# An SSM scan kernel: part of the scan inputs of steps 19 to 24 made on TensorE

**Profile.** The page is one execution under the profiler, slowest core; times in us unless marked ns, Lnnn a source line. Parts: engine busy times, 40 slices in busy tenths (PEclk is TensorE's granted clock), DMA queues, the critical chain, the costliest instruction groups (busy, mean ns, idle before and its releaser), DMA issues.

```text
span 1757.6 us, 22939 instructions; the slowest of 8 cores (1748.7 to 1757.6 us)
## 1 busy us (share of the span) xinstructions
PE 1372.0 (78%) x7180; PEld 1060.9 (60%) x7180; DVE 1673.7 (95%) x1886; ACT 1328.5 (76%) x2473; POOL 1627.6 (93%) x747
## 2 busy tenths in 40 slices
PE   7998888887777887788878877876666677667768
PEld 6676676675666665666656655654445555455556
DVE  2889999999999999999999999999999999999995
ACT  3788877887767888888888766675556677788776
POOL 0489999999999999999999999999999999999994
PEclk9999999998789999999999988786666778888788
DMA  2665666566556665666656655655555555555551
GB/s 77 178 210 185 199 202 201 172 193 212 173 204 210 195 205 174 211 197 208 203 173 201 207 198 178 200 179 181 183 180 180 193 199 173 178 194 200 184 198 37
DMA packets 102222, 326.32 MB, mean 186 GB/s; under 512 B 36022, under 2 KB 53696, under 8 KB 69332
## 3 DMA queue, kind: packets, MB, share of 16 engines
q1 hardware_dynamic: 99380, 322.58, 56.2%
q10 hardware_dynamic: 2720, 2.27, 0.5%
HBM read 301.75 MB, written 23.07 MB: 185 GB/s over the span
## 4 chain that ended last, share of the span: by engine, by line
POOL 35%; issue 27%; ACT 14%; DVE 12%; PE 8%; DMA 2%; ACTq 0%; SPq 0%; DVEq 0%; POOLq 0%
POOL hc L1661 26%; DVE h L1515 9%; POOL decay L1648 7%; ACT decay L1160 4%; DVE u_bank L1508 3%; PE y_bank L669 3%; POOL dtx L1642 2%; ACT u_bank L1180 2%; PE pre_bank L713 1%; ACT gated L1242 1%; PE pre_bank L679 1%; DMA decay<-in_edge_rows 1%; PE post_bank L769 1%; PE u_bank L679 1%; POOL gated L1632 1%
## 5 line engine op out<-in xcount | busy, mean ns | idle before, releaser
L1661 POOL TENSOR_TENSOR hc<-h,bc_rows 128x1024 f32<-128x1024 f32 x512 | 1197.5, 2363 | 83.6 <-DVE h L1515 69.6
L669 PE MATMUL y_bank<-ident,hc 128*128 128x128 f32 x4096 | 637.3, 308 | 213.1 <-POOL hc L1661 206.4
L1515 DVE TENSOR_TENSOR_SCAN h<-decay,carry,u_bank 128x512 f32<-128x512 f32 x644 | 788.8, 1270 | 0.1
L669 PEld LDWEIGHTS y_bank<-ident,hc 128*128 128x128 f32 x4096 | 540.1, 160 | 370.8 <-POOL hc L1661 291.3
L1160 ACT ACTIVATE decay<-dt,A 128x512 f32<-128x512 f32 x744 | 491.0, 714 | 51.0 <-DVE h L1515 48.0
L1508 DVE TENSOR_TENSOR u_bank<-dtx_bank,bc_rows 128x512 f32<-128x512 f32 x744 | 475.6, 689 | 4.7 <-DMA bc_rows<-bc_scratch 4.7
L1648 POOL TENSOR_TENSOR decay<-dtx,bc_rows 128x1024 f32<-128x1024 f32 x140 | 330.6, 2361 | 14.4 <-DMA bc_rows<-bc_scratch 14.3
L1180 ACT ACTIVATE u_bank<-dt,A 128x512 f32<-128x512 f32 x280 | 191.2, 688 | 199.9 <-DVE h L1515 199.6
L1515 DVE TENSOR_TENSOR_SCAN h<-u_bank,carry,decay 128x512 f32<-128x512 f32 x252 | 308.0, 1267 | 19.5 <-issue 13.9
L679 PE MATMUL post_bank<-x_halo,conv_w 128*128 128x256 f32 x504 | 126.9, 399 | 12.5 <-ACT xi L1088 12.0
L679 PE MATMUL pre_bank<-x_halo,conv_w 128*128 128x256 f32 x504 | 126.8, 393 | 0.0
(11 more groups left out here) (197 smaller groups left out, 1376.8 us busy)
## 6 DMA issues: line engine op xcount, KB each, us to landing
bc_rows<-bc_scratch SPq DMA_DIRECT2D x256, 1024.0 KB, 5.7
xi<-xi_scratch SPq DMA_DIRECT2D x24, 512.0 KB, 7.2
z_in<-z_scratch SPq DMA_DIRECT2D x16, 512.0 KB, 5.3
z_scratch<-z_out SPq DMA_DIRECT2D x29, 256.0 KB, 7.1
xi_scratch<-xi SPq DMA_DIRECT2D x16, 256.0 KB, 8.3
xi_scratch<-xi_out SPq DMA_DIRECT2D x16, 256.0 KB, 6.9
x_in<-in_x SPq DMA_DIRECT2D x15, 256.0 KB, 6.2
out<-result SPq DMA_DIRECT2D x15, 256.0 KB, 2.6
```

Source lines behind the costliest of these rows:

```text
L669: return mm(out, in_, ident[:, :], is_transpose=True, start=start, stop=True, skip_group_check=True)
L1515: V.tensor_tensor_scan(h[:, n % RING, a, way], rows[0], rows[1], 0.0 if st.fresh else carry[:, n, a:a + 1], ALU.mult, ALU.add).then_inc(do ...
L1661: G.tensor_tensor(hc[:, n % RING, :, :], h[:, n % RING, :, :], bc_rows[:, n % C_RING, 1, :].rearrange("p (a n) -> p a n", a=1).broadcast_t ...
```

**Old kernel.**

| | before |
|---|---|
| time, median of 3 runs | 1773.14 us (1770.8 to 1773.98) |
| the profiled execution | 1759.73 us, span 1757.6 us on the slowest core |
| spans of the eight cores | 1748.7 to 1757.6 us |
| VectorE busy | 1673.7 us (95%) |
| GpSimd busy | 1627.6 us (93%) |
| TensorE busy | 1372.0 us (78%) |
| ScalarE busy | 1328.5 us (76%) |

**Computes.**

```python
h = silu(depthwise3x3(conv1x1(x)))          # 128 -> 256 channels, 64 x 64
xi, z = split(conv1x1(h)); xi = silu(xi)    # 256 channels each
for k in (forward, backward):               # over the 4096 tokens
    dt, B, C = x_proj_w[k] @ xi             # 16 + 16 + 16 rows
    dt = softplus(dt_proj_w[k] @ dt + dt_proj_b[k]); A = -exp(A_log[k])
    for each of 16 states n:
        h_n = h_n * exp(dt * A_n) + (dt * xi) * B_n    # a scan over the tokens
        y += h_n * C_n
    y += Ds[k] * xi
y = fc2(ln(out_proj(ln(y_forward + y_backward) * silu(z)))) + shortcut
```

**Change tried.** In steps 19 to 24 a third kind of state is added, the turned state. TensorE transposes the next step's `dt*x` (two groups of eight 128x128 transposes into `post_bank`) and the rows of B (four small transposes); ScalarE copies both to SBUF. For each turned state ScalarE writes four diagonal 128x128 matrices of B, and TensorE multiplies the transposed `dt*x` by them into `u_bank`, four products for each half, after the scan before has freed the bank. Neither VectorE nor GpSimd makes that state's input.
Steps 19 and 20 have 4 turned and 4 exchanged states (8 plain), steps 21 to 23 have 5 turned and 3 exchanged (8 plain), step 24 has 4 turned and 3 exchanged (9 plain). Before, all six had 5 exchanged and 11 plain. The `dt*x` of the next step is made in slot 9 in place of 11 where that step has turned states.

```diff
--- before.py
+++ after.py
@@ -99,9 +99,10 @@
     (range(10, 16), ((4, 0), (7, 3), (9, 5), (14, 10))),
     (range(16, 17), ((2, 14), (7, 3), (9, 5), (14, 10))),
     (range(17, 18), ((2, 14), (5, 1), (8, 4), (10, 6), (14, 10))),
-    (range(18, 21), ((2, 14), (4, 0), (8, 4), (10, 6), (12, 8))),
-    (range(21, 24), ((2, 14), (4, 0), (6, 2), (10, 6), (12, 8))),
-    (range(24, 25), ((4, 0), (6, 2), (9, 5), (11, 7), (14, 10))),
+    (range(18, 19), ((2, 14), (4, 0), (8, 4), (10, 6), (12, 8))),
+    (range(19, 21), ((2, 14), (4, 0), (8, 4), (12, 8))),
+    (range(21, 24), ((2, 15), (4, 0), (12, 8))),
+    (range(24, 25), ((2, 14), (4, 0), (12, 8))),
     (range(25, 26), ((4, 0), (6, 2), (10, 6), (14, 10))),
     (range(26, 32), ((2, 14), (7, 3), (11, 7), (13, 9))),
 )
@@ -112,11 +113,23 @@
     (range(9, 10), (1, 2, 4, True, False)),
     (range(10, 17), (2, 3, 5, False, False)),
     (range(17, 18), (2, 4, 5, False, True)),
-    (range(18, 26), (1, 2, 5, True, True)),
+    (range(18, 19), (1, 2, 5, True, True)),
+    (range(19, 21), (1, 2, 5, True, False)),
+    (range(21, 24), (2, 4, 5, False, True)),
+    (range(24, 25), (1, 2, 5, True, False)),
+    (range(25, 26), (1, 2, 5, True, True)),
     (range(26, 32), (2, 3, 5, False, False)),
 )
 
-DTX_SLOT, FIRST_DTX_SLOT = 11, 12
+TURNED = (
+    (range(19, 21), (6, 9, 13, 15)),
+    (range(21, 24), (6, 8, 10, 13, 15)),
+    (range(24, 25), (5, 10, 13, 15)),
+)
+TURN_B_SLOT, TURN_DTX_SLOTS = 6, (11, 13)
+COPY_B_SLOT, COPY_DTX_SLOTS = TURN_B_SLOT + 2, tuple(n + 2 for n in TURN_DTX_SLOTS)
+
+DTX_SLOT, FIRST_DTX_SLOT, TURNED_DTX_SLOT = 11, 12, 9
 
 C_PAIRS = 4
 C_RING = 2 * C_PAIRS
@@ -235,9 +248,40 @@
     return sum(len(exchanged(t)) for t in range(s)) + (sum(state < n for state, _ in exchanged(s)) if n else 0)
 
 
+def turned(s):
+
+    return next((states for steps, states in TURNED if s in steps), ())
+
+
+def is_turned(s, n):
+
+    return n in turned(s)
+
+
+def has_turned(s):
+
+    return s < IMAGES * STEPS and len(turned(s)) > 0
+
+
+def turns_before(s):
+
+    return sum(has_turned(t) for t in range(s))
+
+
+def turned_before(count):
+
+    s, n = divmod(count, STATES)
+    return sum(len(turned(t)) for t in range(s)) + (sum(state < n for state in turned(s)) if n else 0)
+
+
+def unswapped_before(count):
+
+    return count - swapped_before(count)
+
+
 def plain_before(count):
 
-    return count - swapped_before(count)
+    return unswapped_before(count) - turned_before(count)
 
 
 SUMMED_BY_SCALAR = (range(IMAGES * WINS - 1), range(8, 15))
@@ -345,6 +389,7 @@
         var_eps = [sb(f"var_eps{i}", [P, BLOCKS]) for i in range(2)]
         negated = [sb(f"negated{i}", [P, BLOCKS]) for i in range(2)]
         rstd = [sb(f"rstd{i}", [P, BLOCKS]) for i in range(2)]
+        b_cols = [sb(f"b_cols{i}", [P, BLOCKS, STATES]) for i in range(2)]
 
 
         tapped = h[:, :, :, :].rearrange("p a b c -> p (a b c)")[:, 0:HALVES * TAPS * P].rearrange(
@@ -390,6 +435,9 @@
         def hidden_at(q):
 
             return o[:, 2 * q - 2:2 * q, :] if q in (1, 2) else hidden[:, :, :]
+
+        dtx_rows = [t[:, :, :] for t in (yt, o)]
+        b_diag = [t[:, 0, :].rearrange("p (j n) -> p j n", j=BLOCKS) for t in (gate_b, o_t)]
 
         squared = gated[:, :, :].rearrange("p a n -> p (a n)").rearrange("p (j n) -> p j n", j=BLOCKS)
 
@@ -431,6 +479,13 @@
         s_skip_y = sem("skip_added")
         s_y0 = sem("y0_saved")
         s_yt = sem("y_total_ready")
+
+        s_b_turn = sem("b_transposed")
+        s_b_cols = sem("b_columns_copied")
+        s_dtx_turn = sem("dtx_pair_transposed")
+        s_dtx_rows = sem("dtx_rows_copied")
+        s_diag = sem("b_diagonal_ready")
+        s_tu = sem("u_transposed")
 
         s_low = sem("low_ranks_ready")
         s_lowr = sem("low_rows_copied")
@@ -713,6 +768,43 @@
                 mm(pre_bank[:, :], dt_w[:, a * P:(a + 1) * P], low_rows[0:RANK, :],
                    start=True, stop=True).then_inc(s_dtp, 1)
 
+            def turn_b(s1):
+
+                t = turns_before(s1)
+                pe.wait_ge(s_lowr, s1 + 1)
+                wait(pe, s_dtx_rows, 2 * t)
+                for j in range(BLOCKS):
+                    last = mm(post_bank[:, j * LOW:(j + 1) * LOW], low_rows[:, j * P:(j + 1) * P], ident[0:LOW, 0:LOW],
+                              is_transpose=True, start=True, stop=True, skip_group_check=True)
+                last.then_inc(s_b_turn, 1)
+
+            def turn_dtx(s1, i):
+
+                t = turns_before(s1)
+                if i == 0:
+                    pe.wait_ge(s_b_cols, t + 1)
+                    pe.wait_ge(s_dtx, s1 + 1)
+                else:
+                    pe.wait_ge(s_dtx_rows, 2 * t + 1)
+                for j in range(2):
+                    for a in range(HALVES):
+                        at = (2 * i + j) * P
+                        last = turn(post_bank[:, j * INNER + a * P:j * INNER + (a + 1) * P], dtx[:, a, at:at + P], start=True)
+                last.then_inc(s_dtx_turn, 1)
+
+            def turn_u(s, n):
+
+                count = s * STATES + n
+                done = turned_before(count)
+                pe.wait_ge(s_diag, done + 1)
+                pe.wait_ge(s_dtx_rows, 2 * turns_before(s) + 2)
+                for a, freed in ((1, s_h1), (0, s_h)):
+                    pe.wait_ge(freed, count)
+                    for j in range(BLOCKS):
+                        last = mm(u_bank[a][:, j * P:(j + 1) * P], dtx_rows[s % 2][:, j, a * P:(a + 1) * P],
+                                  b_diag[done % 2][:, j, :], start=True, stop=True, skip_group_check=True)
+                    last.then_inc(s_tu, 1)
+
             def add_y(s, n, left, st):
 
 
@@ -877,6 +969,8 @@
                 s, par, nxt = st.s, st.parity, 1 - st.parity
                 for n in range(STATES):
 
+                    if LAG <= n < STATES - 1 and is_turned(s, n + 1):
+                        turn_u(s, n + 1)
                     after_sums = st.early is None and not st.dt_early and n in (3, 4)
                     if not after_sums:
                         project(st, n)
@@ -887,6 +981,8 @@
                         add_y(s, n - LAG, st.left, st)
                     elif not st.first:
                         add_y(s - 1, STATES - LAG + n, None, st)
+                    if n < LAG and is_turned(s, n + 1):
+                        turn_u(s, n + 1)
                     if after_sums:
                         project(st, n)
                     if n == 6 and st.k == 1:
@@ -974,11 +1070,20 @@
                                 pe.wait_ge(s_res, st.p2 + 1)
                             elif st.finish is not None:
                                 pe.wait_ge(s_za, st.finish + 1)
+                            wait(pe, s_dtx_rows, 2 * turns_before(s + 1))
                             turn1(st.p1, 0)
                         if n == 14:
                             turn1(st.p1, 1)
+                    if has_turned(s + 1):
+                        if n == TURN_B_SLOT:
+                            if st.finish is not None:
+                                pe.wait_ge(s_za, st.finish + 1)
+                            turn_b(s + 1)
+                        if n in TURN_DTX_SLOTS:
+                            turn_dtx(s + 1, TURN_DTX_SLOTS.index(n))
                     if st.late is not None and n == 15:
 
+                        wait(pe, s_dtx_rows, 2 * turns_before(s + 2))
                         if st.post1:
                             pe.wait_ge(s_g, 2 * st.p1 + 2)
                         elif st.post2:
@@ -1123,6 +1228,7 @@
 
                 wait(act, s_bcst, 32 * s1)
                 wait(act, s_dtp, 2 * s1)
+                wait(act, s_b_turn, turns_before(s1))
                 nc.scalar.copy(low_rows[:, :], pre_bank[0:LOW, :]).then_inc(s_lowr, 1)
                 act.wait_ge(s_lowr, s1 + 1)
 
@@ -1160,6 +1266,29 @@
                     last = run(decay[:, n % RING, a, :], dt[s % 2][:, a, :], ACT.Exp,
                                scale=A[:, s // WINS % DIRS, a, n:n + 1])
                 last.then_inc(s_decay, 1)
+
+            def copy_b(s1):
+
+                act.wait_ge(s_b_turn, turns_before(s1) + 1)
+                at = post_bank[:, 0:BLOCKS * LOW].rearrange("p (j n) -> p j n", j=BLOCKS)
+                nc.scalar.copy(b_cols[s1 % 2][:, :, :], at[:, :, RANK:RANK + STATES]).then_inc(s_b_cols, 1)
+
+            def copy_dtx(s1, i):
+
+                act.wait_ge(s_dtx_turn, 2 * turns_before(s1) + i + 1)
+                wait(act, s_tu, HALVES * turned_before((s1 - 1) * STATES))
+                nc.scalar.copy(dtx_rows[s1 % 2][:, 2 * i:2 * i + 2, :],
+                               post_bank[:, :].rearrange("p (j n) -> p j n", j=2)).then_inc(s_dtx_rows, 1)
+
+            def make_b_diag(s, n):
+
+                done = turned_before(s * STATES + n)
+                wait(act, s_tu, HALVES * (done - 1))
+                if n == turned(s)[0]:
+                    act.wait_ge(s_b_cols, turns_before(s) + 1)
```

(23 more changed lines are left out.)

**Effect.** Run time stayed within half a per cent, up by 0.46%.

The change makes the kernel slower: 1780.07 us median (1776.27 to 1800.38, 20 runs) beside 1772.93 us (1767.64 to 1793.49, 20 runs) of the kernel before. The ratio is 1.0046, 95% interval 1.0024 to 1.0068. In some runs one die has a lower granted clock and they take some per cent longer; ratios are of the runs counted as fast, and so are not quite those of the medians. The forecast was 1763 us, between 1753 and 1775.

What follows compares the result with a forecast made beforehand. VectorE (50.7 us a step) and GpSimd (51.1) were taken to bind steps 19 to 24 together. At most 17.5 us saved, less 2, 4 and 1 us for late starts, left about 10 us: 1763 us, between 1753 and 1775.

Steps and rivals of the forecast that it cites:

- late starts: TensorE starting late: 2 us taken off the gain in steps 19 and 20, 4 in 21 to 23, 1 in 24.
- what binds: Steps 19 to 24: VectorE at 50.7 us and GpSimd at 51.1 us a step bind together.
- what is saved: Steps 19 to 24: the smaller of VectorE's and GpSimd's savings counts in each step, 17.5 us at most.
- a half is about 1.0 us, inside the 1.2 us of the other half's scan: Turned states: TensorE's products for one half take about 1.0 us at full clock, covered by the other half's 1.2 us scan.
- TensorE's gaps to fill and the clock to rise: Steps 19 to 24: the added TensorE work fills its gaps and lifts the granted clock from 0.64, some late starts left.
- The term of the sum that was mis-sized: Late starts in steps 19 to 24, 2 + 4 + 1 us; a turned state at low clock would wait about 1.2 us.
- room: ScalarE in steps 19 to 24: its idle third holds about 20 added short writes a step and three copies.
- The way named for the other side: Clock stays low, TensorE late for scan inputs and y sums, 2 to 3 us a step, 1781 us; slower given 0.14.

**Why the prediction was wrong.**

**The main cause.** VectorE waits for the products of the turned states, the scan inputs that TensorE makes now. They go to a bank that the scan before has to leave first, and four products, with the handing over on both sides, take longer than the one scan of 1.2 us that could hide them. The waits come to 19.1 us a core in steps 19 to 24. With two of four products left out those steps took 291.6 us in place of 309.4, and 302.1 before the change; nothing else had been touched. At a granted clock of 1.0 a turned state waits 0.27 us, at 0.5 it waits 1.48. The waits at full clock alone would have left a gain; those at the lower clock made it a loss.

**The sum, forecast and measured.** The forecast took 17.5 us off the six steps and gave 7 back for late starts: 10.5 us less. Measured were 7.3 us more, a difference of 17.8. Of it 12.1 are the waits ahead of turned states (19.1 in place of 7), 4.3 the waits ahead of other states (taken for nothing), and about 2 are VectorE's work, which fell by 15.4 us and not by 17.5. (These are figures of core 0, means and medians of the cores, so they don't add up exactly.)

**Right: what binds.** It was said that VectorE and GpSimd bind together, at about 50.7 and 51.1 us a step. Steps 19 to 23 took 50.7 us, and both were busy for 302.1 of 302.1 us. So GpSimd's 51.1 were a little too much.

**Right but for 2 us: what is saved.** It was said that VectorE loses 17 pairs of multiplies of 1.18 us, and that with GpSimd's share the ceiling is 17.5 us. VectorE's busy time fell by 15.4 us and GpSimd's by 17.7 (core 0). The multiplies make 20.1 us; 4.7 of them came back, mainly because a scan that starts after a wait does not overlap its neighbour: two scans in a row took 2.44 us, two parted by a wait 1.28 each, and 45 waits at 0.12 us would make 5.4 (an estimate). With two of four products left out, but other waits left in, 10.5 us of gain were seen.

**Wrong: "a half is about 1.0 us, inside the 1.2 us of the other half's scan".** This step failed: the time of the products alone was held against the scan, and not the whole chain. The four products took 1.12 us at full clock. But the chain also has 0.15 us from the end of the scan to the first product, and 0.1 to 0.2 us from the last product to the next scan: 1.4 us against 1.17 us from one scan's end to the next one's. So even at full clock a turned state waits 0.27 us (112 cases), and 27 of them would give back 7.3 us. The prediction took that term for nothing. Its 7 us for late starts happen to be as large, but stood for TensorE starting late, above all behind the convolution of steps 19 and 20.

**Wrong: "TensorE's gaps to fill and the clock to rise".** This is the step that cost most. On average the clock did rise, from 0.72 to 0.83 over the six steps (core 0). But the clock that counts is the one while the products run, and for 60 of 216 turned states it was 0.5; for 24 more it changed on the way, and for 20, all on cores 6 and 7, it was 0.81 throughout. The first turned state of each step comes behind slots in which TensorE waits for ScalarE (1.71 us ahead of the second dt product in step 21) and for the scan (2.90 us in step 24). The four products of its first half took 2.0 us there and it waited 1.48 us, more than the 1.18 us that it saves. Whether these gaps are what keeps the clock low is not shown.

The Trainium skill, page "TensorE: Matmul & The Clock Gate", section "What's actually happening", says that the throttled clock is the default and that activity lifts it. The trace agrees as far as the mean goes: with 240.9 us of TensorE work in place of 206.8 it was 0.83 in place of 0.72 (core 0). Which products got the higher clock is not in that mean.

By the table of clocks, the low clock cost 19.1 - 7.3 = 11.8 us a core (18.4 - 7.3 = 11.1 on cores 0 to 3), an estimate that takes full-clock waits for all. Without it the six steps would have taken 297.6 us, less than the 302.1 before.

**The term of the sum that was mis-sized.** The wait of a turned state at half clock was put at 1.2 us and was 1.48, close enough. But only 7 us in all were taken off for late starts, where waits of 19.1 us stood. When the products were halved mainly where they had run at the low clock, the steps took 296.7 us, or about 298 if the waits that full clock leaves are put back (an estimate): the low clock turned a gain of 4 to 5 us into a loss of 7.

**Missed, but small.** ScalarE was said to have room, and it has: 224.6 of 309.2 us. Yet order matters more than room. In steps 21 to 24 state 6 was exchanged before and is not now, so its decay is written ahead of the exponentials of state 4, whose scan waited about 0.5 us in steps 21 to 23. In step 24, where the diagonals of the turned state 5 stand ahead of them too, it waited 1.07 us. Waits ahead of states that are not turned are 4.3 us a core. With one diagonal written in place of four they fell to 2.6 (that of step 24 to 0.2, those of steps 21 to 23 hardly), and the steps by 1.5 us.

**The way named for the other side** was the right one in its first half: the clock stays low where it counts, and the scan inputs are late. The y sums were no part of it: with them put ahead of the products the kernel came out at 1.0073 of the time before (1.0035 to 1.0110), in place of 1.0046. The 1781 us given for that way is almost what was measured (1780), but it had been held unlikely.

**Still open.** Idle products on TensorE, four in each of the slots 1 to 4, did not keep the clock up for the first turned state of steps 21 to 23, and no run here shows what would. Nor was a second bank for the scan inputs tried, which should take away the wait for the scan before.

**What to carry to other kernels.**

When work moves to an idle engine but has to fit between two instructions of the busiest one, the sum is not its busy time but the whole chain: release, start, work, hand-over. Compare that chain with the one instruction that covers it; here it missed by 0.27 us on average at full clock, and a move that saves 1.18 us a time can't stand 1.5.

Read TensorE's granted clock in the few microseconds in which the new products will run, and what TensorE waits for just ahead of them, not the clock of the stretch.

Where two engines bind together, both have to be relieved. Here 17 of the 27 turned states took work off VectorE and the other 10 off GpSimd alone, and each of the 27 made VectorE wait. Count the wait for every piece, the saving only for those that take work off the engine that waits.

**What the runs showed of the hardware.**

Eight fp32 products of 128x128 took 2.24 us at full clock and 3.75 us at half, and each left two records. That is 0.28 us a product at full clock; eight others in the kernel before took 1.95 us, 0.24 each. The Trainium skill, page "FP8 and Floating Point Precision", section "TensorE Precision Notes", states that a true fp32 product makes 4 passes through the array. By it, 4 x 128 columns at 2.4 GHz are 0.21 us, an estimate; the 0.24 us agree with that roughly, and the 0.28 us are a third above it.

Idle products could not be relied on to hold the clock: with four of them in each of four slots ahead, the first turned state of steps 21 to 23 still ran at 0.5 on every core, while in step 24, on core 0 behind a wait of 3.17 us, it ran at 1.0.

The granted clock had a third value beside 0.5 and 1.0: on cores 6 and 7 of the changed kernel 20 turned states ran at 0.81 throughout, and the four products of a half took 1.32 us in place of 1.12.

Two 128x512 scans in a row took 2.44 us, each alone 1.28: the second starts about 0.1 us before the first ends, and a wait between them loses that too.
